# Expert block rows scattered to six places per token, and summed at the end

## The diff under test

Each pair's result row now goes to a place of its own (six per token), without adding; the place comes from six inverse tables kept apart in PSUM. The zeroing of the two arrays goes. At the end six rows per token are read and summed on VectorE, GpSimd and TensorE. The one-hots become two wide instructions per tile of 128 tokens on VectorE and one scaling on ScalarE. Gather and scatter each have one wait. TensorE loads the expert's number one block ahead.

```diff
-            for k in range(2):
-                out = acc_d[k].rearrange("(t p) d -> p t d", p=P)
-                sp.dma_start(out, rows_of_zero.to_broadcast([P, NT + 1, D])).then_inc(S["st_zero"], 16)
...
+            for k in range(Y_BUFS):
+                sp.wait_ge(S[f"sc{k}"], 16 * len(range(k, NB, Y_BUFS)))
+            rows = y6_d[0:TOPK * T, :].rearrange("(j t p) d -> p j t d", j=TOPK, p=P)
             for blk in range(NBLK):
-                for k in range(2):
-                    sp.dma_start(accb[:, blk, k, :, :], acc_d[k][blk * BLK:(blk + 1) * BLK, :].rearrange("(t p) d -> p t d", p=P)).then_inc(S[f"ld_acc{blk}"], 16)
+                for j in range(TOPK):
+                    sp.dma_start(yacc[blk][:, j, :, :], rows[:, j, 4 * blk:4 * blk + 4, :]).then_inc(S[f"ld_acc{blk}"], 16)
...
-            po.wait_ge(*late("key_ok", 1))
-            for t in range(NT):
...
-                for j in range(POOL_J):
-                    last = po.tensor_scalar(qoh[:, t % ONE_BUFS, j, :], iota[:, 0:QW], blkf[:, t, j:j + 1], tokn[:, t:t + 1], ALU.is_equal, ALU.mult)
...
             def fetch(i):
                 if i >= XG_BUFS:
-                    po.wait_ge(*late("x_t", i + 1 - XG_BUFS))
-                    po.wait_ge(*late("c_ok", i + 1 - XG_BUFS))
+                    po.wait_ge(*late("s_a", i + 1 - XG_BUFS))
...
-            def add_rows(k):
+            def put_rows(k):
                 po.wait_ge(*late("s_y", k + 1))
-                if k >= 2:
-                    po.wait_ge(S[f"sc{k % 2}"], 16 * (k // 2))
-                po.indirect_dma_start(acc_d[k % 2][:, :], bass.IndirectOffsetOnAxis(ap=idx[:, k:k + 1], axis=0), yb[:, k % Y_BUFS, :], None,
-                                      compute_op=ALU.add).then_inc(S[f"sc{k % 2}"], 16)
+                po.indirect_dma_start(y6_d[:, :], bass.IndirectOffsetOnAxis(ap=home[:, k:k + 1], axis=0), yb[:, k % Y_BUFS, :], None).then_inc(S[f"sc{k % Y_BUFS}"], 16)
...
+            for blk in range(NBLK):
+                po.wait_ge(*late(f"ld_acc{blk}", 16 * TOPK))
+                po.tensor_tensor(yacc[blk][:, 4, :, :], yacc[blk][:, 4, :, :], yacc[blk][:, 5, :, :], ALU.add).then_inc(S["acc_p"], 1)
...
+            def token_numbers(t):
...
+                ac.activation(qoh[:, t % ONE_BUFS, :, :], q0[:, t % 2, :, :], ACT.Copy, scale=tokn[:, t:t + 1]).then_inc(S["q_oh"], 1)
...
                 for j in range(TOPK):
-                    last = mm(bank(1)[:, 0:QW], soh[:, t % ONE_BUFS, j, :], qoh[:, t % ONE_BUFS, j, :],
-                              start=(t == 0 and j == 0), stop=(t == NT - 1 and j == TOPK - 1))
+                    last = mm(found_ps(j), soh[:, t % ONE_BUFS, j, :], qoh[:, t % ONE_BUFS, j, :], start=(t == 0 and j % 3 == 0), stop=(t == NT - 1 and j % 3 == 2))
...
-                        last = pe_.transpose(bank(2 * (blk % 2) + c)[:, t * P:(t + 1) * P], accb[:, blk, 0, t, c * P:(c + 1) * P], ident[:, :])
+                        for j in (0, 2, 4):
+                            last = mm(bank(2 * (blk % 2) + c)[:, t * P:(t + 1) * P], yacc[blk][:, j, t, c * P:(c + 1) * P], ident[:, :], start=(j == 0), stop=(j == 4))
...
-                for j in range(TOPK):
-                    last = ve.tensor_scalar(soh[:, t % ONE_BUFS, j, :], iota[:, :], slotf[:, t, j:j + 1], None, ALU.is_equal)
-                for j in range(POOL_J, TOPK):
-                    last = ve.tensor_scalar(qoh[:, t % ONE_BUFS, j, :], iota[:, 0:QW], blkf[:, t, j:j + 1], tokn[:, t:t + 1], ALU.is_equal, ALU.mult)
-                last.then_inc(S["s_oh"], 1)
...
+                ve.tensor_tensor(q0[:, t % 2, :, :], blocks, bc(blkf[:, t, 0:TOPK].rearrange("p (j o) -> p j o", o=1), QW), ALU.is_equal)
...
+                ve.tensor_tensor(soh[:, t % ONE_BUFS, :, :], slots, bc(slotf[:, t, 0:TOPK].rearrange("p (j o) -> p j o", o=1), P), ALU.is_equal).then_inc(S["s_oh"], 1)
...
-                rstep(ve.tensor_scalar(found[:, :], bank(1)[:, 0:QW], 0.0, dummy[:, 0:1], ALU.is_equal, ALU.mult))
-                ve.scalar_tensor_tensor(out=idx[:, :], in0=bank(1)[:, 0:QW], scalar=-1.0, in1=found[:, :], op0=ALU.add, op1=ALU.add).then_inc(S["idx_ok"], 1)
+                rstep(ve.tensor_reduce(tokf[:, :], found_all().rearrange("p a j b -> p b a j"), AX.XY, ALU.add))
...
+                rstep(ve.tensor_reduce(found[:, :], hits[:, :, :].rearrange("p j b -> p b j"), AX.X, ALU.add))
...
+                ve.tensor_tensor(home[:, :], found[:, :], tokf[:, :], ALU.add).then_inc(S["idx_ok"], 1)
...
-                ve.tensor_tensor(accb[:, blk, 0, :, :], accb[:, blk, 0, :, :], accb[:, blk, 1, :, :], ALU.add).then_inc(S["acc_ok"], 1)
+                for j in (0, 2):
+                    ve.tensor_tensor(yacc[blk][:, j, :, :], yacc[blk][:, j, :, :], yacc[blk][:, j + 1, :, :], ALU.add).then_inc(S["acc_ok"], 1)
```

More of the change, by code:

```diff
@@ L56 @@
 XG_BUFS, Y_BUFS, ONE_BUFS = 6, 4, 4
-POOL_J = 3
 SCATTER_LAG = XG_BUFS + 4
@@ L181, in build @@
             ("keys", [P, NT, E], F32), ("key8", [P, NT, 8], F32), ("slot", [P, NT, 8], I32), ("blkn", [P, NT, 8], I32),
-            ("inrow", [P, NT, 8], I32), ("slotf", [P, NT, 8], F32), ("blkf", [P, NT, 8], F32)])
+            ("inrow", [P, NT, 8], I32), ("slotf", [P, NT, 8], F16), ("blkf", [P, NT, 8], F16)])
         assert end <= R_kT + 10240
         (sgm, pm), end = carve(R_kT + 10240, [("sgm", [P, 2, BLK], F32), ("pm", [P, 3, BLK], F32)])
-        (cnt, nblk, nblkf, cum, base, past, tabf, tab, found, idx), end = carve(end, [
+        (cnt, nblk, nblkf, cum, base, past, tabf, tab, found, tokf, idx, home), end = carve(end, [
             ("cnt", [P, E], I32), ("nblk", [P, E], I32), ("nblkf", [P, E], F32), ("cum", [P, E], F32), ("base", [P, E], F32),
-            ("past", [P, E], F32), ("tabf", [P, 1], F32), ("tab", [P, 1], I32), ("found", [P, QW], F32), ("idx", [P, QW], I32)])
+            ("past", [P, E], F32), ("tabf", [P, 1], F32), ("tab", [P, 1], I32), ("found", [P, QW], F32), ("tokf", [P, QW], F32), ("idx", [P, QW], I32), ("home", [P, QW], I32)])
         assert end <= R_x1T
@@ L190, in build @@
         (soh, qoh), one_end = carve(end, [("soh", [P, ONE_BUFS, TOPK, P], F16), ("qoh", [P, ONE_BUFS, TOPK, QW], F16)])
+        q0 = at("q0", [P, 2, TOPK, QW], F16, R_x1T + K16)
         (xg, sil, yb), y_end = carve(end, [("xg", [P, XG_BUFS, XW], F32), ("sil", [P, 2, I], F32), ("yb", [P, Y_BUFS, D], F32)])
@@ L198, in build @@
         selt = at("selt", [P, NB, E], BF16, R_x1T + K16)
-        accb = at("accb", [P, NBLK, 2, 4, D], F32, R_wo)
+        hits = at("hits", [P, TOPK, QW], F32, R_x1T + K16 + 4096)
+        yacc = [at(f"yacc{i}", [P, TOPK, 4, D], F32, (R_wo, R_wo + 24576, R_q, R_q + 24576)[i]) for i in range(NBLK)]
         ident = sb("ident", [P, P], F32)
@@ L218, in build @@
         tokn = sb("tokn", [P, NT], F32)
+        rowbase = sb("rowbase", [P, TOPK], F32)
+        dummy6 = sb("dummy6", [P, QW], F32)
         zrow = sb("zrow", [P, D], F32)
@@ L292, in build @@
             "w_hi", "w_prep", "e_up", "e_sg", "e_p", "e_hi", "e_lo", "e_dn", "y_acc",
-            "sc0", "sc1", "ld_xg0", "ld_xg1", "ld_xg2", "ld_xg3", "ld_xg4", "ld_xg5")}
+            "sc0", "sc1", "sc2", "sc3", "ld_xg0", "ld_xg1", "ld_xg2", "ld_xg3", "ld_xg4", "ld_xg5")}
         ON_POOL = 4
@@ L301, in build @@
             "acc_ok": ("b_sg", B), "fin_ok": ("b_u", B),
-            "zrow_ok": ("qw_hi", KC), "iota_i": ("h1_lo", B), "iota_ok": ("rs_ok", 5), "q_oh": ("sc_q", NT),
+            "zrow_ok": ("qw_hi", KC), "iota_i": ("h1_lo", B), "iota_ok": ("rs_ok", 5), "q_oh": ("h1_ok", KC * B), "acc_p": ("nrm_k", NBLK),
             "ld_up_w": ("ld_x0", 16), "ld_dn0": ("ld_xa", 16), "ld_dn1": ("ld_xb", 16), "st_zero": ("ld_xc", 16), "st_hx0": ("ld_mod", 16), "st_hx1": ("silu_c", 1), "st_cmb": ("ld_mod2", 16),
@@ L383, in build @@
         hx_d = nc.dram_tensor("token_rows", (T + P, XW), F32).ap()
-        acc_d = [nc.dram_tensor(f"routed{k}", (T + P, D), F32).ap() for k in range(2)]
+        y6_d = nc.dram_tensor("routed", (TOPK * T + QW * P, D), F32).ap()
         dn_pieces = [[], []]
@@ L393, in build, with found_ps, found_all @@
                     r = stop_r
+        def found_ps(j):
+            return banks[0][:, j // 3 * BLK + j % 3 * QW:j // 3 * BLK + (j % 3 + 1) * QW]
+        def found_all():
+            return banks[0][:, :].rearrange("p (a c) -> p a c", a=2)[:, :, 0:3 * QW].rearrange("p a (j b) -> p a j b", j=3)
         def up_block(j):
@@ L433, in _ @@
             sp.wait_ge(*late("zrow_ok", 1))
-            rows_of_zero = zrow[:, :].rearrange("p (o d) -> p o d", o=1)
-            for k in range(2):
-                out = acc_d[k].rearrange("(t p) d -> p t d", p=P)
-                sp.dma_start(out, rows_of_zero.to_broadcast([P, NT + 1, D])).then_inc(S["st_zero"], 16)
             sp.dma_start(hx_d[T:T + P, 0:D], zrow[:, :]).then_inc(S["st_zero"], 16)
@@ L471, in _ @@
                 down_rows(1, dn1, range(blk * E // NBLK, (blk + 1) * E // NBLK))
-            sp.wait_ge(S["sc0"], 16 * ((NB + 1) // 2))
```

(88 more changed lines are left out.)

## The computation

```python
scores = softmax(x @ gate_w.T)
topk_w, topk_ids = lax.top_k(scores, 6)
topk_w = topk_w / (topk_w.sum(-1, keepdims=True) + 1e-20)
combine = einsum('tk,tke->te', topk_w, one_hot(topk_ids, 16))
def body(acc, ew):                      # over the 16 experts
    w13_e, w2_e, c_e = ew
    g, u = split(x @ w13_e.T, 2)        # 176 each
    y = (silu(g) * u) @ w2_e.T
    return (acc + c_e[:, None] * y, None)
out, _ = lax.scan(body, zeros_like(x), (w13, w2, combine.T))
out = out + swiglu(x, sw13, sw2)        # the shared expert
```

## Baseline

| | before |
|---|---|
| median of 3 runs | 729.31 us |
| the profiled execution: time / span | 729.74 / 727.9 us |
| TensorE, VectorE, ScalarE, GpSimd busy | 657.0, 389.5, 346.7, 496.0 us |
| adding scatter on GpSimd (L684) | 111 x 1586 ns |
| gather on GpSimd (L678) | 111 x 996 ns |
| first gather / last scatter issued | 343.22 / 702.46 us |
| granted TensorE clock, 300 to 343 us / 360 to 690 us / 712 to 728 us | 0.78 / 1.00 / 0.50 |
| DMA, 360 to 690 us / 712 to 728 us | 85 / 307 GB/s |

### Its profile

How to read it: one execution, slowest core, us unless ns; L and a number is a source line. 1 busy time by engine, 2 the same in 40 slices (tenths; PEclk the granted TensorE clock), 3 DMA queues, 4 the chain that set the end, 5 groups by cost and what they waited for, 6 DMA issues and landing times.

```text
span 727.9 us, 13620 instructions
## 1 busy us (share of the span) xinstructions
PE 657.0 (90%) x4053; PEld 477.9 (66%) x4053; DVE 389.5 (54%) x1240; ACT 346.7 (48%) x886; POOL 496.0 (68%) x455
## 2 busy tenths in 40 slices
PE   8999997999989999965899999999999999999904
PEld 7889996999879988744565655555555555555503
DVE  6988779989777867897323222222222222222206
ACT  4788798989989654210244432332233233223300
POOL 4578878770876310598787888888788787878640
PEclk8999999999999999986899999999999999999965
DMA  8000001393001129100355555555555555554459
GB/s 308 2 1 1 2 1 45 103 322 88 2 1 37 38 77 288 37 13 0 92 91 82 86 87 86 84 86 90 82 85 89 86 82 88 90 82 84 67 82 314
DMA packets 55716, 61.55 MB, mean 85 GB/s; under 512 B 7800, under 2 KB 49024, under 8 KB 55520
## 3 DMA queue, kind: packets, MB, share of 16 engines
q0 software_dynamic: 21312, 30.02, 25.4%
q1 hardware_dynamic: 33920, 30.07, 13.4%
q10 hardware_dynamic: 416, 0.59, 0.2%
HBM read 37.18 MB, written 23.48 MB: 83 GB/s over the span
## 4 chain that ended last, share of the span: by engine, by line
PE 44%; POOL 24%; issue 15%; DMA 7%; DVE 4%; ACT 3%; SPq 1%; POOLq 0%; DVEq 0%; ACTq 0%
POOL xg L678 9%; PE ps L1453 7%; POOL routed L684 6%; POOL qoh L671 6%; DMA routed<-yb,idx 5%; PE ps L1097 4%; PE ps L1470 3%; PE ps L1303 3%; PE ps L1469 2%; PE ps L1444 2%; PE ps L1224 2%; PE ps L1248 2%; PE ps L1235 2%; PE ps L1249 2%; PE ps L1264 2%
## 5 line engine op out<-in xcount | busy, mean ns | idle before, releaser
L684 POOL DMA_INDIRECT routed<-yb,idx x111 | 176.0, 1586 | 39.3 <-issue 31.1
L1979 DVE SCALAR_TENSOR_TENSOR sw<-sil,cwt,ps 128x176 f32<-128x176 f32 x111 | 44.1, 398 | 250.9 <-ACT sil L986 250.9
L1453 PE MATMUL ps<-up_w,gT 128*128 x444 | 159.7, 483 | 8.2 <-ACT gT L980 4.1
L992 ACT ACTIVATE yb<-ps 128x256 f32<-128x256 f32 x111 | 42.7, 384 | 211.0 <-DMA routed<-yb,idx 188.4
L678 POOL DMA_INDIRECT xg<-token_rows,idx x111 | 110.6, 996 | 37.4 <-issue 30.2
L1453 PEld LDWEIGHTS ps<-up_w,gT 128*128 128x128 f32 x444 | 76.4, 192 | 49.8 <-issue 26.2
L1470 PE MATMUL ps<-dn,swT 48*128 x222 | 77.3, 428 | 0.0
L1469 PE MATMUL ps<-dn,swT 128*128 x222 | 66.4, 381 | 1.6 <-ACT yb L992 1.6
L671 POOL TENSOR_SCALAR qoh<-iota,blkf,tokn 128x112 f16<-128x112 f16 x48 | 40.8, 864 | 35.9 <-DVE blkf L1886 35.9
L986 ACT ACTIVATE sil<-ps,zero 128x176 f32<-128x176 f32 x111 | 45.6, 411 | 25.5 <-PE ps L1453 25.5
L1470 PEld LDWEIGHTS ps<-dn,swT 48*128 48x128 f32 x222 | 32.7, 184 | 36.8 <-issue 36.8
(11 more groups left out here) (275 smaller groups left out, 1418.6 us busy)
## 6 DMA issues: line engine op xcount, KB each, us to landing
up_w<-in_moew SPq DMA_DIRECT2D x4, 1408.0 KB, 12.7
routed<-zrow SPq DMA_DIRECT2D x2, 2176.0 KB, 16.2
accb<-routed SPq DMA_DIRECT2D x8, 512.0 KB, 8.1
wog<-combine SPq DMA_DIRECT2D x2, 1024.0 KB, 6.8
token_rows<-hxb SPq DMA_DIRECT2D x8, 256.0 KB, 2.2
out<-x1T SPq DMA_DIRECT2D x8, 256.0 KB, 2.3
xg<-token_rows,idx POOLq DMA_INDIRECT x111, 2.8
routed<-yb,idx POOLq DMA_INDIRECT x111
```

Source lines behind the costliest of these rows:

```text
L684: po.indirect_dma_start(acc_d[k % 2][:, :], bass.IndirectOffsetOnAxis(ap=idx[:, k:k + 1], axis=0), yb[:, k % Y_BUFS, :], None, compute_op= ...
L1453: last = mm(up_block(j), gT[:, j % 2, kc, :], up_w[:, kc, :, bass.ds(expert[j], 1), :], start=(kc == 0), stop=(kc == KC - 1))
L1979: ve.scalar_tensor_tensor(out=sw[:, j % 2, 0:I], in0=sil[:, j % 2, :], scalar=cwt[:, j % 4:j % 4 + 1], in1=up_block(j)[:, 1, :], op0=ALU.m ...
```

## On the chip

Change in run time: -0.42%.

| | before | after |
|---|---|---|
| median of 12 runs | 729.53 us | 727.35 us |
| ratio (95% interval) | | 0.9958 (0.9941 to 0.9976) |
| span of the profiled execution | 727.9 us | 725.8 us |
| GpSimd busy | 496.0 us | 400.5 us |
| scatter on GpSimd | 111 x 1586 ns | 111 x 988 ns |

The kernel is faster by 0.4%. Behind that small number stand two large ones: the read-back starts 34.3 us earlier, and what follows it takes 32.2 us longer.

A forecast was written before the change was run, and what follows sets the result against it. The prediction took GpSimd's queue to pace the blocks at about 3.18 us each, and TensorE's 2.83 us to become the limit after the change. Sum: 729.3 - 33 - 5 - 1 + 24 + 5 = 719 us, range 706 to 738.

The forecast's parts named there:

- start of the block loop: Ahead of the blocks: one-hots end about 5 us earlier, index-table reductions add about 4 us on VectorE, 1 us gained.
- sums at the end: After the read-back: the last quarter's longer sums and 24 matmuls in place of 8 transposes add about 5 us.
- block loop and drain: Expert blocks and the wait for the last scatters: 33 us gained in the blocks, about 5 us in the drain.
- bytes read back: At the end: six rows per token, 12.6 MB in place of 4.2 MB, cost about 24 us more.
- The plain scatter costs what the gather does, and TensorE's 2.83 us becomes the limit.: In the blocks: GpSimd falls from about 3.18 to about 2.6 us a block, below TensorE's 2.83 us.
- The 0.30 us ahead of each indirect DMA may stay with one wait.: On GpSimd in the blocks: the 0.30 us ahead of each scatter and gather may well stay.
- 95 blocks gain 0.35 us each, 33 us, and the drain 5 us.: About 95 blocks paced by GpSimd gain 33 us; scatters not following each other's landings shorten the drain by about 5 us.
- The one-hots end about 5 us earlier, the tables cost about 4 us: 1 us gained.: Ahead of the first block: one-hots move to VectorE and ScalarE, reductions for two index tables join VectorE; 1 us gained.
- 8.4 MB more at 355 GB/s take 24 us.: Read-back at the end: the added bytes arrive at the earlier read-back's rate, near 355 GB/s, and take about 24 us.
- The last part's longer sums add about 5 us.: At the very end: the last quarter's longer sums and 24 matmuls in place of 8 transposes add about 5 us.

## Looking back

### Why the gain was 2 us and not 10

**Main cause.** The scatter without adding does free the block loop of GpSimd, and that is worth about 36 us; the six-fold read-back and its sums at the end take 32 us of it back. The kernel before, with nothing changed but the add dropped from the scatter, took 695.26 us against 730.48 us. From the read-back's issue to the end it took 21.8 us before and takes 54.1 us now. With all six rows read but only the sums of before, that stretch took 46.7 us and the kernel 718.28 us: the bytes alone cost 24.9 us, and the new sums 7.4 us on top. With only two rows read and the new sums, it took 37.8 us and the kernel 710.55 us: the sums alone would cost 16.0 us, but beside the larger read-back more than half of that is hidden.

The forecast was 719 us, a gain of 10 us, as the sum of five terms; measured was 727.35 us, a gain of 2 us. The time lies in the range that was given (706 to 738 us), but the forecast held a gain above 0.5% for likeliest, and it was 0.4%. The two large terms came out within 2 us of the forecast and the two small ones did not; all four misses lie on the same side and add up to 8 us. The step that failed most is the start of the block loop, where a gain of 1 us was forecast and 2.1 us were lost; next come the sums at the end, 7.4 us in place of 5. What each step gave, on the traces (spans 727.9 and 725.8 us; the drain is what lies between the last block and the read-back):

| step | forecast | measured |
|---|---|---|
| block loop and drain | -38 us | -36.4 us |
| start of the block loop | -1 us | +2.1 us |
| bytes read back | +24 us | +24.9 us |
| sums at the end | +5 us | +7.4 us |

- *The plain scatter costs what the gather does, and TensorE's 2.83 us becomes the limit.* Right. The scatter fell from 1586 to 988 ns on GpSimd and the blocks' spacing from 3.18 to 2.83 us. That it was the add, and not the merged waits or the separate places, is shown by the run with the add dropped alone: 987 ns and 2.84 us with all waits left in.
- *The 0.30 us ahead of each indirect DMA may stay with one wait.* Right: it is 0.30 us ahead of gathers and scatters with two waits in the kernel before, ahead of the changed kernel's scatters with one, and ahead of the first gathers, which have none.
- *95 blocks gain 0.35 us each, 33 us, and the drain 5 us.* Nearly right in the sum, wrong in the split, so the agreement is partly luck. From the fifth block's start to the read-back's issue it took 348.2 us before and takes 311.8 us now. Between the fifth and the last block's turning the gain is 26.7 us (326.9 against 300.3 us), since TensorE in the kernel before kept 2.83 us for longer than was assumed, up to the 35th block at 443 us:

```profile
440.00 0.44 PE L1444 MATMUL ps<-ident,xg 128*128 128x128 f32 x2
...
442.83 0.44 PE L1444 MATMUL ps<-ident,xg 128*128 128x128 f32 x2
...
445.75 0.44 PE L1444 MATMUL ps<-ident,xg 128*128 128x128 f32 x2
...
448.87 0.44 PE L1444 MATMUL ps<-ident,xg 128*128 128x128 f32 x2
```

  So 76 blocks were paced by GpSimd, and not 95. Until then the scatters fell behind TensorE; ScalarE's copies into the result buffers then waited 2.1 to 2.4 us each for scatters to land (438 to 452 us). The backlog was paid in the drain: behind the last block's turning the gain is 9.8 us (21.3 against 11.5 us). The last scatter was issued 7.6 us after TensorE's last matmul of a block (702.46 against 694.85 us) and is now issued 0.7 us after it (669.17 against 668.46 us).
- *The one-hots end about 5 us earlier, the tables cost about 4 us: 1 us gained.* This step failed: the fifth block started 2.1 us later (359.95 against 357.85 us) in place of 1 us earlier. In two runs of kernels equal to the changed one up to there it started 0.7 and 2.5 us later: a loss in all three, of uncertain size. The one-hots' last product on TensorE started at 340.56 us, against 340.88 us before. VectorE now makes them all, about 1.64 us a tile, where GpSimd had needed 40.84 us for its 48. But after each of the first three groups of four tiles VectorE waits 1.50 us for a silu of the shared expert that now stands in ScalarE's order behind the new scalings, and in the kernel before it did not wait there:

```profile
309.98 0.85 ACT L969 ACTIVATE qoh<-q,tokn 128x672 f16<-128x672 f16 x1 [0.78 <-DVE soh L1915]
310.75 0.67 ACT L980 ACTIVATE sgm<-ps,zero 128x512 f32<-128x512 f32 x1
...
311.45 0.69 DVE L1979 TENSOR_TENSOR pm<-sgm,ps 128x512 f32<-128x512 f32 x1 [1.50 <-ACT sgm L980]
```

  That is the changed kernel's timeline around the end of the first group. Three such waits are 4.5 us, about the 5 us that did not come; that they are the cause is read from the trace, and no run took them away. The tables then cost what was forecast: the first block started 4.0 us later (351.89 against 347.88 us), of which 2.1 us were left at the fifth block. With four of their operations moved behind the addition that TensorE waits for, the way from the first reduction to the first block took 2.04 us less (8.54 in place of 10.58 us), and the kernel 724.9 us.
- *8.4 MB more at 355 GB/s take 24 us.* Right: 24.9 us, as the run with six rows read and the sums of before shows. Between 685 and 712 us the DMA engines moved 352 GB/s in the changed kernel. The Trainium skill, page "DMA: Bandwidth & Descriptors", section "Where 436 GB/s comes from", puts the HBM side's limit for one core at about 358 GB/s; the 352 GB/s here lie just below that, and no run here shows whether this limit is what held them.
- *The last part's longer sums add about 5 us.* Mis-sized: 7.4 us. For the last part alone, an addition of 128 x 1024 on VectorE took 1.23 us before. Now two follow each other beside one on GpSimd, and the first takes 1.2 us and the second 3.4 us, which ends 1.1 us after GpSimd's: 4.52 us for the last part. Once GpSimd had nothing left to add, in the run with two rows read back, the pair took 2.35 us. Behind it the last part's 24 matmuls took 5.62 us, where the 8 transposes had taken 1.97 us. Additions and matmuls are thus 3.3 and 3.7 of the 7.4 us. The granted clock was 1.00 of 2.4 GHz there (717 to 722 us), after TensorE had been busy for 16.8 of the 22 us from 690 to 712 us; the first part's 24 matmuls took 7.24 us at 0.77. The transposes before ran at 0.50.

The Trainium skill, page "SBUF — State Buffer", section "Who interferes with whom", says that VectorE and GpSimd share one pair of SBUF ports, and that this pair is an exclusive lock. The second addition's 3.4 us beside GpSimd and 1.2 us without it agree with that.

### What to carry to other kernels

When an adding store is what holds the pace, look at where its sum will be made instead, and price it at the rate the end of the kernel has shown: here a cheaper store inside an overlapped loop (0.6 us less, 111 times) was paid for by 8.4 MB more in a stretch where only the sums overlap them. Two such costs that overlap must be taken away one at a time and both ways round: here the sums are worth 16.0 or 7.4 us, without or with the bytes. A forecast that is the difference of two terms of 30 us must have each of its small terms from the trace as well: here 3 us at the start and 2 us in the sums were half of the 10 us that were forecast. Before work is moved from one engine to another to free the first, look at what stands behind it in the second one's order, as here a silu stood behind the scalings and VectorE waited 1.50 us for it, three times.

### What the runs showed of the hardware

- An indirect scatter of 128 rows of 1 KB costs GpSimd 1586 ns when it adds and 988 ns when it doesn't. The whole queue's packets fell from 21312 to 10656 for the same 30.02 MB.
- GpSimd's idle time of 0.30 us ahead of an indirect DMA was the same with no wait (the first gathers), one (the changed kernel's scatters) and two (the kernel before), as long as they were met.
- With three times the bytes and the same 512 KB loads, the read-back kept its rate: about 355 GB/s before (three quarters of 4.2 MB in the 8.84 us between first and last sum), 352 GB/s between 685 and 712 us after.
